# Attention: row maxima of two heads by one VectorE instruction over two neighbouring PSUM banks

## What was changed

Banks 0 to 3 are allocated as two pairs, and one reduction reads both banks of a pair and writes two maxima. Each exponential waits for the reduction of its pair. The number of elements that are reduced stays the same; the reductions go from 256 of 128x512 to 128 of 128x2x512.

```diff
-        bank = [ctx.enter_context(nc.psum_tensor(f"bank{i}", [P, 512], F32)) for i in range(8)]
+        pair_bank = [ctx.enter_context(nc.psum_tensor(f"bank{i}{i + 1}", [P, 2, 512], F32)) for i in (0, 2)]
+        bank = [pair_bank[i // 2][:, i % 2, :] for i in range(4)]
+        bank += [ctx.enter_context(nc.psum_tensor(f"bank{i}", [P, 512], F32)) for i in range(4, 8)]
...
             def exponent(uu):
                 m, u = divmod(uu, U)
-                act.wait_ge(s["neg_max_done"], uu + 1)
+                act.wait_ge(s["neg_max_done"], uu // 2 + 1)
...
                     dve.wait_ge(s["sc_done"], m * NT + q + 1)
-                    for h in range(HG):
+                    for h in range(0, HG, 2):
                         u = q * HG + h
-                        nc.vector.tensor_reduce(neg_max[:, m % 2, u:u + 1], s_bank[h][:], AX.X, ALU.max,
+                        nc.vector.tensor_reduce(neg_max[:, m % 2, u:u + 2], t["pair_bank"][h // 2][:], AX.X, ALU.max,
                                                 negate=True).then_inc(s["neg_max_done"], 1)
```

More of the change, by code:

```diff
@@ L121, in build_program @@
         stage_attention(nc, a, sem, bank, dict(
-            ident=ident, had=had, cols=cols, modc=modc, ffn_scale=ffn_scale, neg_half=neg_half,
+            pair_bank=pair_bank, ident=ident, had=had, cols=cols, modc=modc, ffn_scale=ffn_scale, neg_half=neg_half,
             mod_acc=mod_acc, attn_d=attn_d, wd_d=wd_d, out_gate_d=out_gate_d, tile_a=tile_a, tile_b=tile_b,
```

## The computation

```python
attn = jnp.einsum('bhqd,bhkd->bhqk', q, k) * scale
attn = jax.nn.softmax(attn, axis=-1)     # over all 512 keys: exp(s - row max) / row sum
attn = attn * tril                       # the mask comes after the softmax
out = jnp.einsum('bhqk,bhkd->bhqd', attn, v)
```

## The kernel as it stood

| what | value |
|---|---|
| time, median of 3 runs (lowest to highest) | 1030.14 us (1029.49 to 1031.58) |
| time of the profiled execution, and its span | 1031.31 us, 1029.5 us |
| busy over the span: PE, DVE, ACT, POOL | 94%, 66%, 42%, 33% |
| the same from 200 to 300 us, inside the attention: PE, DVE, ACT, POOL | 95.17, 82.83, 84.28, 81.64 of 100 us |
| row maxima L931, DVE, x256 | 158.8 us busy, 682 ns each |
| exponentials L690, ACT, x256 | 174.7 us busy, 698 ns each |
| L690 waits for neg_max L931 (60 to 405 us) | 10.1 us in 20 waits |
| scores L508 wait for L690 (60 to 405 us) | PE 10.5 us in 35 waits |

### Profiler output for the unedited kernel

The page is one execution under the profiler, slowest core; times in us unless marked ns, Lnnn a source line. Parts: engine busy times, 40 slices in busy tenths (PEclk is TensorE's granted clock), DMA queues, the critical chain, the costliest instruction groups (busy, mean ns, idle before and its releaser), DMA issues.

```text
span 1029.5 us, 15026 instructions
## 1 busy us (share of the span) xinstructions
PE 972.5 (94%) x5337; PEld 731.5 (71%) x5337; DVE 681.7 (66%) x1115; ACT 431.2 (42%) x1026; POOL 336.6 (33%) x443
## 2 busy tenths in 40 slices
PE   4899989999999999876899999999999999999998
PEld 2666666566666666654688888888888888888886
DVE  5788787798787796876445555545545455545788
ACT  4388888888888886355211111111111111111100
POOL 1479588587797767653200000000000000000000
PEclk9899999999999999887999999999999999999999
DMA  9102400502202601510521120210302102100242
GB/s 336 69 1 93 133 12 22 198 30 77 68 12 94 215 2 63 203 43 1 122 41 21 27 35 1 42 21 3 55 4 41 21 1 41 21 1 1 82 133 92
DMA packets 109482, 63.84 MB, mean 62 GB/s; under 512 B 89224, under 2 KB 90060, under 8 KB 107872
## 3 DMA queue, kind: packets, MB, share of 16 engines
q1 hardware_dynamic: 106592, 56.56, 19.5%
q10 hardware_dynamic: 2688, 6.29, 1.6%
q0 software_dynamic: 128, 0.03, 0.0%
HBM read 47.11 MB, written 15.75 MB: 61 GB/s over the span
## 4 chain that ended last, share of the span: by engine, by line
PE 50%; DVE 1%; issue 0%; DVEq 0%
PE bank L1676 34%; PE bank L1694 16%; PE bank L1162 1%; DVE gab L1792 1%; DVE arena L1796 0%; DVE act_f L1748 0%; DVE pair_x_hi L1754 0%; DVEq L1795 0%; DVE pair_x_lo L1756 0%; DVEq L1736 0%; DVEq L1746 0%
## 5 line engine op out<-in xcount | busy, mean ns | idle before, releaser
L1723 ACT ACTIVATE act_f<-bank,ffn_scale 128x512 f32<-128x512 f32 x64 | 44.1, 689 | 400.6 <-PE bank L1676 400.6
L931 DVE TENSOR_REDUCE neg_max<-bank 128x1 f32<-128x512 f32 x256 | 158.8, 682 | 53.4 <-PE bank L508 53.2
L690 ACT ACTIVATE probs<-bank,neg_max 128x512 f32<-128x512 f32 x256 | 174.7, 698 | 15.7 <-DVE neg_max L931 15.1
L1748 DVE SCALAR_TENSOR_TENSOR act_f<-bank,ffn_scale,act_f 128x512 f32<-128x512 f32 x64 | 48.0, 750 | 181.0 <-PE bank L1676 180.9
L671 ACT ACTIVATE probs_t<-bank 128x128 f32<-128x128 f32 (+3 forms) x256 | 106.4, 445 | 45.6 <-PE bank L532 45.4
L532 PEld LDWEIGHTS bank<-ident,probs 128*128 128x128 f32 x640 | 74.6, 141 | 69.3 <-issue 54.2
L532 PE MATMUL bank<-ident,probs 128*128 128x128 f32 x640 | 106.5, 281 | 4.2 <-ACT ht_f L641 2.4
L1089 POOL TENSOR_SCALAR_AFFINE_SELECT probs_t<-probs_t 128x128 f32<-128x128 f32 x256 | 82.2, 332 | 79.4 <-ACT probs_t L671 77.7
L1767 DVE TENSOR_TENSOR arena<-bank,arena 128x512 f32<-128x512 f32 x112 | 77.2, 690 | 40.5 <-PE bank L1694 37.4
L1676 PE MATMUL bank<-h_hi,wug_hi 128*128 128x512 f32 x256 | 100.4, 392 | 1.8 <-DVEq L1736 1.8
L1676 PE MATMUL bank<-h_lo,wug_hi 128*128 128x512 f32 x256 | 100.2, 392 | 0.0
(11 more groups left out here) (229 smaller groups left out, 1796.3 us busy)
## 6 DMA issues: line engine op xcount, KB each, us to landing
tile_a<-in_L_attn_x SPq DMA_DIRECT2D x4, 1024.0 KB, 6.6
wdn<-in_L_ffn_W_down SPq DMA_DIRECT2D x4, 1024.0 KB, 4.9
tile_b<-in_L_wmod SPq DMA_DIRECT2D x4, 1024.0 KB, 6.7
wd_d<-wdn SPq DMA_DIRECT2D x4, 1024.0 KB, 9.0
raw_ug<-in_L_ffn_W_up SPq DMA_DIRECT2D x28, 128.0 KB, 3.0
raw_ug<-in_L_ffn_W_gate SPq DMA_DIRECT2D x28, 128.0 KB, 3.1
raw_dn<-wd_d SPq DMA_DIRECT2D x56, 64.0 KB, 2.3
attn_d<-attn_out SPq DMA_DIRECT2D x12, 256.0 KB, 2.0
```

Of the source, the lines that this page charges most:

```text
L690: nc.scalar.activation(probs[:, u % HG, :], s_bank[u % HG][:], ACT.Exp, bias=neg_max[:, m % 2, u:u + 1], accum_out=row_sum[:, m % 2, u:u + ...
L931: nc.vector.tensor_reduce(neg_max[:, m % 2, u:u + 1], s_bank[h][:], AX.X, ALU.max, negate=True).then_inc(s["neg_max_done"], 1)
L1723: nc.scalar.activation(act_f[:, ib % 2, :], g_bank[ib % 2][:], ACT.Silu, scale=fs[:, 1, e * EB + ib:e * EB + ib + 1]).then_inc(s["silu_don ...
L1748: nc.vector.scalar_tensor_tensor(out=f, in0=u_bank[ib % 2][:], scalar=fs[:, 0, e * EB + ib:e * EB + ib + 1], in1=f, op0=ALU.mult, op1=ALU. ...
```

## Measured

The edit cost 0.89% of the run time.

| | before | after |
|---|---|---|
| time, median of 4 runs each on the same chip (lowest to highest) | 1029.82 us (1027.54 to 1031.58) | 1038.55 us (1038.07 to 1040.23) |
| ratio, 95% interval | | 1.0089 (1.0066 to 1.0112): slower |
| profiled execution: its time, and span | 1031.31 us, 1029.5 us | 1038.81 us, 1037.0 us |
| row maxima, DVE | 256 of 682 ns, 158.8 us busy | 128 of 1218 ns, 150.7 us busy |
| exponentials' waits for the maxima, 60 to 405 us | 10.1 us in 20 waits | 21.0 us in 42 waits |

The row maxima took 8 us less of VectorE's time and the kernel became 8.7 us slower. (Neighbouring reductions overlap by some 80 ns, so their busy time is less than count times length.) Here are the rounds that answer to the earlier trace rows: VectorE and ScalarE timelines of the kernel after, the same tile, only the reductions and the first exponential of each round.

A forecast was written before the change was run, and what follows sets the result against it. The prediction took the ring of scores, first maximum, four exponentials and next scores as the bound. Delays of 0.52 + 0.53 + 0.2 = 1.25 us a tile gave 20 us over 16 tiles, taken as 18: 1048 us, range 1040 to 1053.

The forecast's parts named there:

- The cause: Attention rounds: the first exponential now waits for two banks, so the first maximum comes 0.53 us later.
- a ring: Attention stage: scores, first row maximum, four ScalarE exponentials, then next scores into the same banks set the pace.
- The sizes of the pieces: Row maxima: merged pair 0.68 + 0.53 = 1.21 us; a tile grows by 0.52 + 0.53 + 0.2 = 1.25 us.
- VectorE's saving: Row maxima: a merged pair saves 0.08 us, some 0.15 us of VectorE time a round, while VectorE mostly waits anyway.
- The third and fourth exponentials: Each attention round: they lose nothing, as the second pair of maxima is done 2.35 us after the scores.
- the count: Whole attention: 16 tiles grow by 20 us; tiles with extra norm or gate work hide a part, leaving 18 us.

## Looking back

### Why the prediction was right in its direction and wrong in its size

The prediction said 1048 us, 18 us slower, between 1040 and 1053; the kernel took 1038.55 us against 1029.82, 8.7 us slower. (Against the kernel before's median over 35 other executions, 1028.17 us, it would be 10.4.)

**The cause was right.** The prediction said that scores, first maximum, four exponentials and the next scores form a ring, and that the first exponential would now wait for two banks. That is the main cause of the measured slowdown: with the four single reductions kept and only the exponentials made to wait for pairs, the kernel took 1043.88 us against 1028.38, so the later release is enough by itself. In the kernel after, the first exponential of a round starts 1.26 us after the reduction in 57 of 64 rounds, where 0.72 to 1.04 us were read in four rounds before. With the first two heads alone merged, the scores of an undisturbed tile start at the same distances, to 0.02 us, as with both pairs merged.

**The sizes of the pieces were right.** The merged reduction was put at 1.21 us, with the second bank as an estimate of 0.53, and took 1.22. VectorE's saving was put at 0.15 us a round; it is 2.48 - 2.36 = 0.12. The Trainium skill, "VectorE: DVE Perf Modes", section "The perf-mode tier table (the rule you actually need)", has the reduction at one element a cycle whatever its source. The trace agrees: 512 more elements cost 1218 - 682 = 536 ns, 1.05 ns each. A tile was said to grow by 0.52 us in one round, 0.53 in the next two together and 0.20 in the fourth, 1.25 us in all; a tile without other work grew by 0.53, 0.48 and 0.22, 1.23 us.

**The third and fourth exponentials were said to lose nothing.** The reason given, that the second pair is done 2.35 us after the scores, wasn't enough: the third exponential had started 2.22 us after the first reduction began. With both pairs merged it held all the same, because the first two exponentials slip as well and the third starts at 2.76 us. With the last two heads alone merged the third slipped by 0.24 us in one round of each tile, and that kernel took 1033.37 us against 1028.38; 3.5 us of this is that slip, by an estimate of 0.22 us in 16 tiles, and the rest is open. So merging the last pair alone isn't free either.

**The step that failed was the count: "tiles with extra norm or gate work hide a part of it; I take 18".** It took 2 us off 20; in the profiled executions the attention grew by 9.14 us. Beside the attention GpSimd works on a Hadamard transform of the weights W_down, in steps called butterflies. With these cut short to 8 elements in both kernels, where VectorE is hardly disturbed, the attention grew by 12.93. Tiles are counted from 0 to 15 here, each has four rounds. Of the 7.1 us between 20 and that, 4.2 lie in tiles 1 to 8, which grow by 5.6 us instead of 8 x 1.23. They carry extra norm or modulation transposes: in the first round of tiles 1, 2, 3, 6 and 7 ScalarE comes to the first exponential 1.53 us after the reduction begins, before and after alike, because of its own copies (a matmul's results, queries and keys, transposed exponentials), and the 1.22 us of the merged reduction hide in them. This is ScalarE after the change, the round whose reductions began at 208.57 us:

```profile
207.97 0.68 ACT L652 ACTIVATE qk_raw<-bank,cols 128x512 f32<-128x512 f32 x1
...
209.13 1.08 ACT L673 ACTIVATE probs_t<-bank 128x512 f32<-128x512 f32 x2 [0.48 <-PE bank L534]
...
210.10 0.69 ACT L692 ACTIVATE probs<-bank,neg_max 128x512 f32<-128x512 f32 x1
```

The last exponential row has no wait: the maximum was ready at 208.57 + 1.22 = 209.79 us. Behind a fourth round TensorE itself can come last: the scores ahead of these rows, at 207.37 us, waited for no exponential. Most of the rest, 2.3 us, lies in the first and the last tile (0.47 and -0.33 us instead of 1.23 each). In the last tile two additions of VectorE took 3.44 us beside other work of GpSimd before the change and 1.38 after it, and that round got 0.98 us shorter, with or without the butterflies. I had read one ordinary tile and multiplied it by sixteen, while ten of the sixteen aren't ordinary.

**A further 3.8 us (12.93 less 9.14) went for the most part to two things that the prediction didn't have.** One, 1.8 us in tiles 4 to 8, is how VectorE and GpSimd meet. In the kernel before, four SBUF instructions of VectorE took 3.94 us beside GpSimd's butterflies, 1.91 us with the butterflies cut short, and 3.04 us after the change, when they met at another moment. Where VectorE was the last to arrive, such a round got shorter with the change, though the next one could give it back: that tile grew by 0.62 us against 0.53 with the butterflies cut short. The gain that stayed lies in tile 4 (0.33 against 0.92) and above all in tile 8 (-0.24 against 0.91), where a cast took 1.49 us before and 0.52 after. The kernel before was hit harder by this, and the change is credited with the difference by luck of timing.

The other, 1.6 us, is the TensorE clock in the last tile: it read 0.50 from 394 to 396 us in the profiled kernel before and that round took 6.91 us, against 5.30 at 1.00 with the butterflies cut short and 5.58 at 1.00 after the change. It came behind a pause of TensorE that three kernels had and the changed one didn't: the kernel before, the same with the butterflies cut short, and that with the last two heads alone merged. In the second of these the clock stayed at 1.00, so whether the change earns these 1.6 us stays open. All this rests on one trace of each kernel; the medians, 8.7 against 11.5 us, point the same way, but with 10.4 in place of 8.7 they would hardly differ.

The Trainium skill, "GPSIMD Engine Reference", section "1. Specifications", says that GpSimd's SBUF interfaces are shared with VectorE, with contention for instructions in a two-port mode or with two SBUF inputs. The trace agrees for the two additions of two SBUF tensors each in the last tile, which took 3.44 us in the kernel before, 2.9 of them beside two-input operations of GpSimd, and 1.38 after, 0.6 of them beside such a one. The four instructions above have one SBUF tensor, and no run shows in which mode they went. The row maxima read PSUM and stayed between 673 and 693 ns in the kernel before, from 60 to 420 us.

**The last 1.85 us of the spans lie behind the attention.** A 20 us stretch around the second norm's transforms had a mean granted clock of 0.83 before and 0.89 after, and 0.83 with heads 0 and 1 alone merged and 1.00, the full 2.4 GHz, with the exponentials of the kernel before waiting for pairs. The kernels with 0.83 needed 612.0 and 612.3 us from the end of the attention on, the one with 0.89 needed 610.2 and one with 1.00 needed 609.3. What tips it stays open: no run changed it alone, so it isn't shown that the change to the maxima earns it.

### What to carry to other kernels

Merging two small instructions moves the first result back by most of the length of one; count the fixed time saved (here 0.06 us a reduction) against that delay (0.53 us) wherever a consumer on the ring starts with the first result. Before multiplying the cost of one round by their number, sort the rounds by what ends last in each: here a cost of 1.23 us a tile came near in the six tiles 9 to 14 alone, which grew by 6.91 us, 1.15 each. A difference of a few microseconds between two versions can come from instructions of VectorE and GpSimd that meet at other moments, or from the granted clock of a round or a stage that wasn't touched, so read the lag stage by stage before it is explained.

### What the runs showed of the hardware that was not expected

- A signal of 2 on the merged reduction, behind a wait, went with a later start: 1.28 us after the start of the scores instead of 1.21. It was 0.07 to 0.08 us in nearly each round without extra work, and with a signal of 1 and otherwise the same work it was gone (1040.67 us against 1044.48, timed on two chips). Whether the wait is then issued as an instruction of its own wasn't looked at.
- One reduction over two neighbouring PSUM banks shows no surcharge at the border of the banks: 1215 ns median against 681 for one bank, so 534 ns for 512 elements more, where a further instruction for them adds 0.60 us.
- TensorE's clock fell after a short pause in some executions and not in others. The windows of 2 us of the kernel before show it, in the stage behind the attention (us, then busy us and counts of PE, PEld, DVE, ACT, POOL, then granted clock, DMA share, GB/s; PEld is TensorE's weight load):

```profile
466.00:468.00 2.00, 0.00 (x0) 0.00 (x0) 2.00 (x4) 1.28 (x3) 1.52 (x1) 0.99 0.00 0
468.00:470.00 2.00, 0.74 (x4) 0.74 (x5) 1.81 (x3) 0.00 (x0) 0.00 (x0) 0.50 0.00 0
```

  TensorE did nothing from 466 to 468 us and then ran at 0.50, the 1.2 GHz level, until about 475 us. With the exponentials waiting for pairs the same pause, and the work behind it, passed at 1.00:

```profile
481.40:483.40 2.00, 0.00 (x0) 0.00 (x0) 2.00 (x4) 1.11 (x3) 1.35 (x1) 1.00 0.00 0
483.40:485.40 2.00, 0.91 (x7) 0.73 (x8) 1.63 (x3) 0.21 (x1) 0.00 (x0) 1.00 0.00 0
```
